# Four graph layers in one kernel: relation banks counted singly, the last steps written out, loop edges hinted

## What was changed

It does four things.

1. Each of a block's three relation products raises `l3_full` by itself, in the order bank 2 (ACT's), 0, 1 (DVE's). PE waits for ACT alone before bank 2 and for the matching one of DVE's two scalings before banks 0 and 1. DVE waits for each bank by itself.
2. DVE does the scalings of block b before the sum of block b - 1 (`relation_terms`, `relation_sum`), so the sum and `finish` stand one step later; ACT does its scaled copies of block b before the `std` for the group that ended with b - 1.
3. The steps after s = 24 are written out by hand on PE, ACT and DVE. W2a of the last group goes ahead of Wlin of the last but one; `third_x` of the last two groups and the `finish` calls get places of their own.

```diff
         def aligned(engine, begin, end):
+            return nc.Fori(begin, end, engines=bass.OrderedEngineSet([engine.engine]), hint_back_edge=True,
+                           head_slot={engine.engine: 0})
+        def placed(engine, begin, end):
             return nc.Fori(begin, end, engines=bass.OrderedEngineSet([engine.engine]),
                            head_slot={engine.engine: 0})
+        def hinted(engine, begin, end):
+            return nc.Fori(begin, end, engines=bass.OrderedEngineSet([engine.engine]), hint_back_edge=True)
...
-            with aligned(pool, 0, pairs) as i:
+            with placed(pool, 0, pairs) as i:
...
-            with dve.Fori(HI, pairs) as i:
+            with hinted(dve, HI, pairs) as i:
...
@@ PE
-                if b:
-                    pe.wait_ge(l3_used, b)
-                    pe.wait_ge(l3_usedA, b)
-                for j in range(3):
-                    last = pe.matmul(rel_banks[j][:, 0:6 * C], T1[0:C + 1, cols(b)],
...
-                last.then_inc(l3_full, 1)
+                for j in (2, 0, 1):
+                    if b and j == 2:
+                        pe.wait_ge(l3_usedA, b)
+                    if b and j < 2:
+                        pe.wait_ge(l3_used, 2 * b - 1 + j)
+                    pe.matmul(rel_banks[j][:, 0:6 * C], T1[0:C + 1, cols(b)],
...
-                for s in range(SLOTS3):
-                    tail = conv and 0 < s < NB
+                for s in range(NB):
+                    tail = conv and s > 0
...
+                second_z(NG - 1)
+                second_b(NG - 2)
+                relations(17)
+                second_a(NG - 1)
+                second_lin(NG - 2)
+                relations(18)
+                relations(19)
+                third_x(NG - 2)
+                second_b(NG - 1)
+                relations(20)
+                second_lin(NG - 1)
+                relations(21)
+                third_x(NG - 1)
+                for b in range(22, NB):
+                    relations(b)
@@ ACT
-                    act.wait_ge(l3_full, b + 1)
...
-                    if b in [g[-1] for g in GROUPS]:
-                        std(b // 4 * 4, b + 1)
+                    scale_terms(b)
+                    if b - 1 in [g[-1] for g in GROUPS]:
+                        std((b - 1) // 4 * 4, b)
+            copy_single(ring2(0, NG - 1, 1), P, P)
+            relu(NG - 2, MM_MLP[1] + 3 * NG - 5, ring2(2, NG - 2, 4), 4 * P, 3)
+            scale_terms(17)
+            relu(NG - 1, MM_MLP[1] + 3 * NG - 4, ring2(1, NG - 1, 1), P, 2)
+            scale_terms(18)
+            std(20, 24)
+            scale_terms(19)
+            copy_single(T1[0:C, 20 * P:24 * P], 4 * P, C)
+            relu(NG - 1, MM_MLP[1] + 3 * NG - 2, ring2(2, NG - 1, 1), P, 3)
+            scale_terms(20)
+            std(24, 25)
+            std(16, 20)
+            scale_terms(21)
+            copy_single(T1[0:C, 24 * P:25 * P], P, C)
+            for b in range(22, NB):
+                scale_terms(b)
+            std(20, 24)
+            std(24, 25)
@@ DVE
+            def relation_terms(b):
+                if b >= 2:
+                    dve.wait_ge(prod_summed, b - 1)
+                for j in range(2):
+                    dve.wait_ge(l3_full, 3 * b + 2 + j)
+                    tt(prodL3[b % 2][:, 6 * C * j:6 * C * (j + 1)].rearrange("p (r c) -> p r c", c=C),
...
             def relation_sum(b):
...
-                        relation_sum(b)
-                        if b in [g[-1] for g in GROUPS]:
-                            finish(b // 4 * 4, b + 1)
+                        relation_terms(b)
+                    if b >= 1:
+                        relation_sum(b - 1)
+                        if b - 1 in [g[-1] for g in GROUPS]:
+                            finish((b - 1) // 4 * 4, b)
+                for b in range(NB - LAG, NB):
+                    if b == 18:
+                        third_x(NG - 2)
+                    relation_terms(b)
+                    if b == 20:
+                        third_x(NG - 1)
+                    relation_sum(b - 1)
+                    if b == 20:
+                        finish(16, 20)
+                    if b == 24:
+                        finish(20, 24)
+                relation_sum(NB - 1)
+                finish(NB - 1, NB)
```

More of the change, by code:

```diff
@@ L360, in build @@
         LAG = 8
-        SLOTS3 = NB + LAG
         tmin_small = at(26575, EP, 5, dt=I16)
@@ L500, in _ @@
                     load_step(i, u)
-            with sp.Fori(HI, pairs - 1) as i:
+            with hinted(sp, HI, pairs - 1) as i:
                 for u in range(2):
@@ L842, in _ @@
                     step1(i, u, True)
-            with pe.Fori(HI, pairs) as i:
+            with hinted(pe, HI, pairs) as i:
                 for u in range(2):
@@ L948, in relations @@
                     pe.wait_ge(tp_evac, hTs[b // 4])
-                if b:
-                    pe.wait_ge(l3_used, b)
-                    pe.wait_ge(l3_usedA, b)
-                for j in range(3):
-                    last = pe.matmul(rel_banks[j][:, 0:6 * C], T1[0:C + 1, cols(b)],
-                                     Wrel[:, 6 * j:6 * j + 6].rearrange("k r n -> k (r n)"), start=True, stop=True)
-                last.then_inc(l3_full, 1)
+                for j in (2, 0, 1):
[4 more added lines that the diff above has]
+                    pe.matmul(rel_banks[j][:, 0:6 * C], T1[0:C + 1, cols(b)],
+                              Wrel[:, 6 * j:6 * j + 6].rearrange("k r n -> k (r n)"), start=True, stop=True).then_inc(
+                        l3_full, 1)
             def layers(conv):
@@ L1209, in _ @@
                     step1(i, u, u == 0)
-            with act.Fori(HI, pairs) as i:
+            with hinted(act, HI, pairs) as i:
                 for u in range(2):
@@ L1268, in _, with scale_terms @@
             act.wait_ge(counts_ready, 1)
-            for s in range(SLOTS3):
+            def scale_terms(b):
+                act.wait_ge(l3_full, 3 * b + 1)
+                if b >= 2:
+                    act.wait_ge(prod_summed, b - 1)
+                for k in range(6):
+                    r = 12 + k
+                    last = act.activation(prodL3[b % 2][:, r * C:(r + 1) * C], rel_banks[2][:, k * C:(k + 1) * C],
+                                          ACT.Copy, scale=cntR[:, b].rearrange("p a r -> p (a r)")[:, r:r + 1])
+                last.then_inc(l3_usedA, 1)
+            for s in range(NB):
                 for gi, g in enumerate(GROUPS):
@@ L2018, in third_x @@
                 g = GROUPS[gi]
-                s, n, k = slice(g[0], g[-1] + 1), len(g), MM_MLP[1] + 3 * gi + 2
+                s, n, k = slice(g[0], g[-1] + 1), len(g), MM_MLP[1] + 3 * gi + 2 + (gi == NG - 2)
+                if gi == NG - 2:
+                    dve.wait_ge(mm_evac, k)
                 dve.wait_ge(mm_full, k + 1)
@@ L2025, in third_x @@
                 d().then_inc(x_done, 1)
-            def relation_sum(b):
[L2028 to L2033, removed]
+            def relation_terms(b):
+                if b >= 2:
+                    dve.wait_ge(prod_summed, b - 1)
+                for j in range(2):
+                    dve.wait_ge(l3_full, 3 * b + 2 + j)
+                    tt(prodL3[b % 2][:, 6 * C * j:6 * C * (j + 1)].rearrange("p (r c) -> p r c", c=C),
+                       rel_banks[j][:, 0:6 * C].rearrange("p (r c) -> p r c", c=C),
+                       bc(cnts[:, b, 6 * j:6 * j + 6], C), ALU.mult).then_inc(l3_used, 1)
+            def relation_sum(b):
                 d()
@@ L2069, in layers @@
                 count_all()
-                for s in range(SLOTS3):
-                    if conv and s < NB:
+                for s in range(NB):
+                    if conv:
                         conv_sum(1, s, acc3, 2 * C)
```

## The computation

```
x = layernorm(x + attention(x))            # per edge: k[src] * q[dst], exp, segment sums
x = layernorm(x + aggregate_and_gru(x))    # per edge: mean, min, max, std over dst, then a GRU
x = layernorm(x + gin(x))                  # two rounds of (h + sum of neighbours), MLPs, Wlin
# relation layer; only the last of its three weight sets reaches the result
T  = einsum('ne,reo->rno', x, weights[2])  # 18 relations, 64 x 64 each
m0 = T[type, src] + biases[2][type]; m1 = T[type + 9, dst] + biases[2][type + 9]
hidden = segment_sum(cat(m0, m1), cat(src, dst)) / max(count, 1)
x = layernorm(x + hidden)
```

## Where the time went without the edit

| what | value |
|---|---|
| median of 3 runs | 2996.64 us (2996.12 to 2997.23) |
| the profiled execution's own time | 2994.94 us |
| span, first to last instruction | 2993.3 us |
| busy: PE, DVE, ACT, POOL | 1465.2, 2097.2, 1204.0, 1788.1 us |
| mean granted TensorE clock | 0.600 |
| chain that ended last | POOL 14%, PE 13%, DVE 11%, issue 11%, ACT 7% of the span |
| the page's 40 slices, PEclk | 7556666566556566765555555555555555689885 |

### Profiler output for the unedited kernel

How to read it: one execution, slowest core, us unless ns; L and a number is a source line. 1 busy time by engine, 2 the same in 40 slices (tenths; PEclk the granted TensorE clock), 3 DMA queues, 4 the chain that set the end, 5 groups by cost and what they waited for, 6 DMA issues and landing times.

```text
span 2993.3 us, 29090 instructions
## 1 busy us (share of the span) xinstructions
PE 1465.2 (49%) x4582; PEld 636.2 (21%) x4583; DVE 2097.2 (70%) x3654; ACT 1204.0 (40%) x3238; POOL 1788.1 (60%) x1818
## 2 busy tenths in 40 slices
PE   2124555566544544344344444444334222679995
PEld 1101111121111111113111111111111001666552
DVE  6747777887766766676778888887677687343554
ACT  0013333343333344441556656665455553111221
POOL 3357777777777777741777777677777770030111
PEclk7556666566556566765555555555555555689885
DMA  5132222222222222220222222222222110074210
GB/s 138 50 76 58 58 58 61 57 61 54 60 58 61 62 62 63 62 45 22 55 61 58 58 68 58 58 57 57 57 58 54 31 30 6 1 270 167 86 36 5
DMA packets 124347, 186.67 MB, mean 62 GB/s; under 512 B 62045, under 2 KB 79154, under 8 KB 124127
## 3 DMA queue, kind: packets, MB, share of 16 engines
q0 software_dynamic: 57776, 89.59, 13.1%
q1 hardware_dynamic: 48894, 70.70, 7.5%
q10 hardware_dynamic: 17618, 25.71, 2.4%
HBM read 146.04 MB, written 39.84 MB: 62 GB/s over the span
## 4 chain that ended last, share of the span: by engine, by line
POOL 14%; PE 13%; DVE 11%; issue 11%; ACT 7%; DVEq 3%; DMA 2%; POOLq 1%; ACTq 0%; SPq 0%
POOL arena L551 14%; ACT arena L1201 4%; PE mm L689 4%; DVE red L1845 3%; PE mm L831 2%; PE hist L883 2%; PE l L953 2%; PE l L883 1%; PE tp L883 1%; DVE arena L2036 1%; PE tp L673 1%; DVE arena L1868 1%; DMA arena<-kv_tab,rec 1%; ACT T L1186 1%; ACT T L1187 1%
## 5 line engine op out<-in xcount | busy, mean ns | idle before, releaser
L551 POOL DMA_INDIRECT arena<-b_tab,lin x815 | 810.2, 994 | 352.2 <-issue 339.2
L551 POOL DMA_INDIRECT arena<-kv_tab,rec x815 | 808.6, 992 | 258.6 <-issue 238.7
L749 PE MATMUL l<-arena,identB 128*128 128x512 bf16 x996 | 404.1, 575 | 519.8 <-DVE arena L1736 510.5
L1201 ACT ACTIVATE arena<-arena,lin 128x64 f32<-128x64 f32 x1984 | 479.6, 333 | 0.0
L1845 DVE TENSOR_REDUCE red<-arena 128x128 f32<-128x2048 f32 x189 | 459.6, 2486 | 13.6 <-issue 12.8
L831 PE MATMUL mm<-Wslots,eaT 48*128 48x512 f32 x248 | 234.2, 1097 | 391.9 <-ACT eaT L1195 389.9
L1736 DVE TENSOR_SCALAR arena<-arena,digit 128x512 bf16<-128x512 int16 x744 | 257.6, 414 | 57.0 <-PE l L749 43.0
L771 PE MATMUL hist<-arena,oh_lo 125*128 125x225 bf16 x400 | 170.6, 583 | 246.8 <-DVE arena L1707 246.8
L749 PEld LDWEIGHTS l<-arena,identB 128*128 128x128 bf16 x996 | 116.7, 129 | 796.0 <-DVE arena L1736 615.3
L1198 ACT ACTIVATE arena<-arena 128x1024 f32<-128x1024 f32 x62 | 65.5, 1057 | 441.6 <-DVE arena L1868 441.6
L554 POOL DMA_INDIRECT out<-arena,infoR x25 | 24.7, 989 | 299.1 <-DVEq L2044 239.2
(11 more groups left out here) (385 smaller groups left out, 2545.6 us busy)
## 6 DMA issues: line engine op xcount, KB each, us to landing
arena<-at_tab SPq DMA_DIRECT2D x50, 800.0 KB, 4.5
at_tab<-T ACTq DMA_DIRECT2D x25, 800.0 KB, 3.4
arena<-kv_tab,rec POOLq DMA_INDIRECT x815, 2.5
arena<-b_tab,lin POOLq DMA_INDIRECT x815, 2.4
at_pack<-arena SPq DMA_DIRECT2D x25, 256.0 KB
T<-at_pack SPq DMA_DIRECT2D x25, 256.0 KB, 2.7
lin_tab<-lin ACTq DMA_DIRECT2D x62, 64.0 KB, 1.6
lin<-lin_tab SPq DMA_DIRECT2D x62, 56.0 KB
```

The costliest lines, as they stand in the source:

```text
L551: return pool.indirect_dma_start(dst, None, table, offs(ap=index, axis=0))
L749: last = pe.matmul(l3[:, 0, :], identB[:], hot[:, j], start=False, stop=True, skip_group_check=True)
L1201: last = act.activation(dst[:, s], hh[u][:, s, 0:C], ACT.Identity, bias=bias[:, s:s + 1])
```

## On the chip

Run time went down by 0.6%.

| | before | changed |
|---|---|---|
| median, in the same comparison | 2996.93 us (2996.12 to 2997.45) | 2978.46 us (2975.31 to 2982.89) |
| ratio, 95% interval | | 0.994 (0.9922 to 0.9957) |
| span of the profiled execution | 2993.3 us | 2979.4 us |

What follows compares the result with a forecast made beforehand. GpSimd's gathers bound the edge loops, DVE's back edge about 20 turns; PE's waits and clock falls cost the last stage. Cycles 13.5 plus tail 19.7 less hints 2.6 saves 30.6 us: 2966 us, range 2948 to 2983.

Steps and rivals of the forecast that it cites:

- The gap before W2a and what comes next: Last stage, each four-step cycle: PE's idle gap of some 3.2 us goes, a 1.7 us wait before Wlin replaces it.
- One fall of two kept: Last stage's cycles: of two drops of PE's clock to 1.2 GHz one stays, 3.4 us; three cycles save 13.5 us.
- The tail: End of the last stage: DVE becomes the bound, its waits for PE shrink from 26.7 to some 5.4 us; gain 19.7.
- Wlin for it stands behind ACT's `std` and has just landed: Tail, `third_x` of group 5: its Wlin products are there in time, so DVE's 3.9 us end at 16.7 without a wait.
- Counting the banks alone worth nothing in the cycles: Last stage's cycles: freeing relation banks singly gains nothing, as PE never waits for them before 2905 us.
- The hints: `hint_back_edge=True` on loops of DVE, ACT, PE and SP: one register instruction, 0.13 us, at 20 turns, 2.6 us lost.
- second ring: Second edge loop: a chain through ACT, PE and DVE, 33.34 us a turn, with DVE's back edge once; hint adds 0.13.
- a stall at each of 20 edges that the hints would take off: Rival, loops' back edges: a fetch stall of 2.69 us stands there now; hints save 54 us more, 2910 us; chance 0.02.
- The rival of a fetch brought by the hint at each edge: Loops' back edges: the hint makes each of 20 turns wait 2.69 us for instructions, 54 us, 3018 us; chance 0.08.
- the sign given for "wrong": Last stage: `second_z` of group 5 later than 2895 us was one of the listed signs that the forecast fails.
- full clock: Rival, last stage: the clock is kept in most cycles, saving 23.7 us there and 22 in the tail; 2951 us; chance 0.15.
- waits that only move: Rival, last stage: clock falls twice a cycle as now, tail at 1.2 GHz; 14.7 us saved, 2982 us; chance 0.13.

Runs made afterwards that it cites:

- Spreading Wlin: Changed kernel without hints, square root behind the next step's W2b relu, Wlin products one step later, two after every six adjacency products: 2947.64 us, 0.9826 against the kernel before.
- earlier relu: Changed kernel without hints, with ACT's square root for `finish` put behind the W2b relu of the next step: 2965.23 us, 0.9893 against the kernel before.

## Looking back

### Why the prediction was right, and where it was not

**The gap before W2a and what comes next: right.** The gap went, a wait before Wlin took its place, 1.64 us against the 1.7 worked out, ended by ACT's relu as named. Moving the `std` took the wait away.

**One fall of two kept: right.** The cycles were forecast at 34.6 us each, and 36.36, 34.77 and 34.72 were measured; the one of 36.36 ran at 0.86. In sum 11.4 us were gained instead of 13.5 (10.1 to 11.5 over the four traces with this order of the cycles). Spreading Wlin agrees that the kept fall goes with its small products.

**The tail: right in kind, mis-sized.** DVE's waits fell to 6.0 us, below the 10 given. `finish` of blocks 20 to 23 ends at 2964.06 us, 58.0 us after block 24's adjacency products (2.4 us after 2903.69, counted as in the forecast) instead of the 53.6 forecast: 15.3 us gained, not 19.7. The first term that failed is "Wlin for it stands behind ACT's `std` and has just landed". DVE waited 1.8 us for it, as the copy and the W2b relu stand behind that `std` too and eight small products at 1.2 GHz follow. The earlier relu takes that wait off. The rest is small and spread: block 20 waited 2.4 us instead of 1.7, blocks 21 to 24 took 16.1 us instead of 15.2, and some 0.9 us lies in blocks 18 and 19 and the later layer norms.

**Counting the banks alone worth nothing in the cycles: not refuted.** In the tail it is worth 6 us alone; most of the tail's gain needs the order written out.

**The hints: mechanism right, sum too small.** The forecast was 20 x 0.13 = 2.6 us lost. An edge costs less, 0.07 to 0.09 us in the second ring and 0.02 in the first, whose edge the forecast took to be the same. But the forecast looked at the turns alone. It missed the exit of DVE's first loop (2.3 us of stall, by the estimate some 0.7 of it on the path) and, on ACT, the copies torn apart in straight code far behind the loops. All hints together cost the kernel before 8 us (4 to 12), of which some 3.5 are placed.

By the Trainium skill (Runtime: NRT & Kernel Launch, Instruction fetch mechanics) a taken branch to code that isn't resident stalls for a fetch; the rival drawn from it, a stall at each of 20 edges that the hints would take off, is refuted here: the turns got longer by 0.09 us. The rule itself is not, as its condition isn't met: no packet lies in these turns, so their code is resident. The rival of a fetch brought by the hint at each edge (2.69 us) fell too; something of its size stands at the exit alone.

**Not in the forecast:** the 5.3 us of the clock between the loops and the last stage, and 1.7 in the first cycle. Because of them the sign given for "wrong", `second_z` of group 5 later than 2895 us, came true (2903.69) although the cycles did what was said. Against the forecast the trace is short by 16.8 us: 2.1 in the cycles, 4.8 in the tail, 2.9 up to the end of the loops, little of it the hints', and 5.3 and 1.7 in these two places. The rivals with full clock and with waits that only move both failed: one fall of two stayed. The time alone would not say so: 2978.46 us lies nearer to the 2982 of the waits that only move than to the 2966 forecast, and it is the cycles (105.85 us, not 114) that tell them apart. That the time fell inside the range owes something to its width of 35 us.

### What to carry to other kernels

A row of small matmuls can lower TensorE's clock without any idle time in it (32.86 us at a clock of 0.90, PE busy throughout); strewn between long products one step later the same work kept 2.4 GHz (29.2 us). By the ratios that was worth some 20 us here, against some 26 for the reordering without hints and 6 for the earlier relu. When a wait is removed, read what stands behind the same instruction in the same engine's program: here moving one square root behind the next relu gave the next gain. The hints on these loops, whose bodies are resident, gained nothing; they were paid for at one loop's exit and, with hints on ACT, in code far behind the loops.

### What the runs showed that was not expected

- The clock falls at other places from trace to trace, in work that a change does not touch: 203.3 to 209.4 us for the same products between the second loop and the last stage. The times of one kernel spread over up to 14 us on one chip, and the prices of small parts don't add up; how much of either the clock makes is not shown.
- Leaving the first piece of DVE's first loop stalls for 2.75 to 2.93 us with the hint and for 0.48 without; leaving that of its second loop does not stall with either.
- With hints on ACT, two instruction packets instead of one and a gap of 1.9 to 2.8 us within six copies that ran through in 1.33 us before.
